# A transformer kernel: the first feed-forward stage spread over the tail slots of attention

### What does this kernel compute?

```python
x = x + attn_a(layernorm(x))   # differential attention: 16 heads, 2 causal softmax maps each
x = x + ffn(layernorm(x))      # F1
x = x + attn_b(layernorm(x))   # causal linear attention, 16 heads
x = x + ffn(layernorm(x))      # F2

# attn_a, per head:
attn = softmax(A1) - lam * softmax(A2)
O = attn @ V
O = O / sqrt(mean(O * O) + 1e-5) * rms_scale * 0.2
out = O @ Wo
# attn_b: q, k = elu(.) + 1; out = (q . cumsum(k v)) / (q . cumsum(k)); out @ Wo.T
# ffn: W1 = sum_k w_k A1_k @ B1_k (128 x 512), W2 likewise (512 x 128)
h = gelu(x @ W1); out = h @ W2
```

### Which lines change?

- On the tail slots, VectorE makes the copies of the products, of the outputs and of the columns, which ScalarE made, and the squares of the last two sequences; the last sequence's difference and normalising go from GpSimd to VectorE.
- F1's rows and columns go from ScalarE to VectorE (`feed_rows_vector`, `feed_columns_vector`), and read the moments themselves.
- F1's blocks 0 and 1 go up earlier: the transpose of block 0 in tail slot 4, its up-projections in slot 6, its gelu on ScalarE from slot 6, block 1 in slots 6 to 9. The last root (slot 12) stands between the gelus of blocks 1 and 2. Block 2's down-projection, and block 3, go among the slots 1 to 3 of linear attention.
- So that buffers don't clash, F1's tiles move out of the arena into room that is free by then (`qk_parts`, `a1T`), linear attention's tiles are laid out anew, and the last block uses other PSUM banks than the blocks before it.

```diff
-        TAIL = UPS + 1
+        TAIL_PV = L_PV - 1
         TAIL_OUT = L_OPT - UPS
...
+        def in_tail(it):
+            return it == UNITS // SLOTS
...
                 b = seq(it, j, L_NORM)
-                if (j - L_NORM) % UPS == 0 and live(b, SEQS):
+                if (j - L_NORM) % UPS == 0 and live(b, SEQS - 1):
                     pool.wait_ge(root, FIRST + b + 1)
...
                 n = unit(it, j, L_PV)
-                if live(n, UNITS):
+                if live(n, UNITS) and not in_tail(it):
...
             def squares(it, j):
                 b = seq(it, j, L_SQ)
-                if (j - L_SQ) % UPS == 0 and live(b, SEQS):
+                if (j - L_SQ) % UPS == 0 and live(b, SEQS - 2):
...
+            def copy_products(it, j):
+                n = unit(it, j, L_PV)
+                if live(n, UNITS):
+                    r = (j - L_PV) % 2
+                    dve.wait_ge(pv_done, n + 1)
+                    dve.wait_ge(ott_done, n - 1)
+                    nc.vector.tensor_copy(ot_sb[:, r, :], ps[:, O_BANK + r, 0:SEQ]).then_inc(ot_copied, 1)
+            def copy_outputs(it, j):
+                n = unit(it, j, L_OT)
+                if live(n, UNITS):
...
+                    nc.vector.tensor_copy(o_sb[:, v, :, UMAPS * u:UMAPS * u + UMAPS, :],
+                                          src[:, :, :, 0:DV + 1]).then_inc(o_copied, 1)
+                b = seq(it, j, L_OPT)
+                if (j - L_OPT) % UPS == 0 and live(b, SEQS):
+                    dve.wait_ge(nT_done, FIRST + b + 1)
+                    nc.vector.tensor_copy(oT.rearrange("p a b c -> p (a b c)"), ps[:, M_BANK, :])\
+                        .then_inc(oT_done, 1)
+            def last_differences():
+                b = SEQS - 1
+                num = o_sb[:, b % 2].rearrange("p t (h c) d -> p (t h) c d", c=2)
+                inv = rden.rearrange("p t (h c) -> p (t h) c", c=2)
+                dve.wait_ge(rden_done, b + 1)
+                dve.wait_ge(normed, FIRST + b)
+                nc.vector.tensor_tensor(rden2, rden.rearrange("p t (h c) -> p t h c", c=2)[:, :, :, 1],
+                                        lam[:].unsqueeze(1).to_broadcast([P, TPS, HEADS]),
+                                        op=ALU.mult).then_inc(post, 1)
+                nc.vector.tensor_tensor(o1.rearrange("p t h d -> p (t h) d"), num[:, :, 0, 0:DV],
+                                        inv[:, :, 0:1].to_broadcast([P, TPS * HEADS, DV]),
+                                        op=ALU.mult).then_inc(post, 1)
...
+            def tail_squares(it, j):
+                b = seq(it, j, L_SQ)
+                if (j - L_SQ) % UPS == 0 and live(b, SEQS):
+                    dve.wait_ge(post, FIRST + 4 * b + 4)
+                    dve.wait_ge(nT_done, FIRST + b)
+                    nc.vector.scalar_tensor_tensor(out=o_n.rearrange("p t h d -> p (t h d)"),
+                                                   in0=o1.rearrange("p t h d -> p (t h d)"), scalar=1.0 / DV,
+                                                   in1=o1.rearrange("p t h d -> p (t h d)"),
+                                                   op0=ALU.mult, op1=ALU.mult).then_inc(sq_done, 1)
+            def last_sequence(it, j):
+                b = seq(it, j, L_NORM)
+                if (j - L_NORM) % UPS == 0 and b == SEQS - 1:
+                    dve.wait_ge(root, FIRST + b + 1)
+                    nc.vector.tensor_tensor(
+                        o_n.rearrange("p t h d -> p (t h) d"), o1.rearrange("p t h d -> p (t h) d"),
+                        mrms.unsqueeze(2).to_broadcast([P, TPS * HEADS, DV]),
+                        op=ALU.mult).then_inc(normed, 1)
...
                 else:
                     shift_low(it, j)
+                    copy_products(it, j)
                     residual(it, j)
+                    copy_outputs(it, j)
+                    last_sequence(it, j)
+                    tail_squares(it, j)
                     mean_squares(it, j)
...
+                if b == SEQS - 1 and (j - L_DEN) % UPS == 0:
+                    last_differences()
...
-        hT, at = carve(at, (2, FCH, BT * P))
-        f_xn, at = carve(at, (2, BT, D))
-        f_xnT, at = carve(at, (2, BT * P))
-        feed_end = at
+        hT = qk_parts[:].rearrange("p u h c t -> p (u h c t)")[:, 0:4 * FCH * BT * P].bitcast(F32)\
+            .rearrange("p (k c t) -> p k c t", k=2, c=FCH)
+        feed_home = a1T[:].rearrange("p c d -> p (c d)").rearrange("p (u k t) -> p u k t", u=2, k=2)
+        f_xn, f_xnT = feed_home[:, 0].rearrange("p k (t d) -> p k t d", t=BT), feed_home[:, 1]
...
+        def columns_bank(S, k):
+            return k % 2 if S is F2 else 0 if k < BLOCKS - 1 else 7
+        def up_bank(S, k, c):
+            return 2 + c if S is F2 else 1 + c if k < BLOCKS - 1 else 3 + c
+        def down_bank(S, k):
+            return 6 + k % 2 if S is F2 else 5 + k % 2 if k < BLOCKS - 1 else 7
...
+        def feed_rows_vector(dve, S, k):
+            dve.wait_ge(S["rstd"], k + 1)
+            if k >= 2:
+                dve.wait_ge(S["xT"], k - 1)
+            for t in range(BT):
+                tile = BT * k + t
+                last = nc.vector.tensor_scalar(f_xn[:, k % 2, t, :], xs[:, tile, :], moments[:, tile, 0:1],
+                                               rstd[:, tile:tile + 1], op0=ALU.subtract, op1=ALU.mult)
+            last.then_inc(S["xn"], 1)
+        def feed_columns_vector(dve, S, k):
+            dve.wait_ge(S["xT"], k + 1)
+            if k >= 2:
+                dve.wait_ge(S["up"], FCH * (k - 1))
+            nc.vector.tensor_copy(f_xnT[:, k % 2, :], ps[:, columns_bank(S, k), :]).then_inc(S["xnT"], 1)
...
-            if k >= 2:
-                pe.wait_ge(S["xnT"], k - 1)
+            behind = 2 if S is F2 else 1
+            if k >= behind:
+                pe.wait_ge(S["xnT"], k + 1 - behind)
             for t in range(BT):
...
-        def feed_up_tensor(pe, S, k):
+        def feed_up_tensor(pe, S, k, chunks=range(FCH)):
             pe.wait_ge(S["xnT"], k + 1)
-            for c in range(FCH):
+            for c in chunks:
                 if k > 0:
                     pe.wait_ge(S["gelu"], FCH * (k - 1) + c + 1)
-                nc.tensor.matmul(ps[:, 2 + c, :], w1[:, c * P:(c + 1) * P], f_xnT[:, k % 2, :],
+                nc.tensor.matmul(ps[:, up_bank(S, k, c), :], w1[:, c * P:(c + 1) * P], f_xnT[:, k % 2, :],
...
-        at = feed_end
+        kv, at = carve(late_end, (2, TPS, E1, D))
+        prod, at = carve(at, (2, E1, D))
+        phi, at = carve(at, (2, TPS, 2 * D))
+        low, at = carve(0, (2, TPS, 2 * D))
         xn, at = carve(at, (2, TPS, D))
         xnT, at = carve(at, (2, TPS * P))
-        low, at = carve(at, (2, TPS, 2 * D))
-        phi, at = carve(at, (2, TPS, 2 * D))
         vb, at = carve(at, (2, TPS, D))
-        kv, at = carve(at, (2, TPS, E1, D))
-        prod, at = carve(at, (2, E1, D))
...
+                    if b == 0 and i < FCH:
+                        pe.wait_ge(F1["gelu"], FCH * (BLOCKS - 1) + i + 1)
...
                 def amid_attend(slot):
-                    if slot == TAIL - 3:
+                    if slot == 1:
                         act.wait_ge(mom2_done, FIRST + 2 * SPB * 3)
-                        block_log(act, F1, 0, 1, 2)
-                        block_rstd(act, F1, 0, 1, 2)
-                    if slot == TAIL - 2:
-                        feed_rows_scalar(act, F1, 0)
-                        feed_rows_scalar(act, F1, 1)
-                    if slot == TAIL - 1:
-                        feed_columns_scalar(act, F1, 0)
-                        feed_columns_scalar(act, F1, 1)
+                        block_log(act, F1, 0, 1)
+                        block_rstd(act, F1, 0, 1)
+                    if slot == 3:
+                        block_log(act, F1, 2)
+                        block_rstd(act, F1, 2)
+                    if slot == L_ROOT - UPS:
+                        load_log_exp(act)
+                    if slot == TAIL_PV - 1:
+                        for b in range(SEQS - PARTS, SEQS):
+                            act.wait_ge(parts_out[b % PARTS], 48 * (b // PARTS + 1))
                         load_table(act, ACT.Gelu_apprx_tanh)
-                    if slot == TAIL + 1:
                         feed_gelu_scalar(act, F1, 0)
-                        load_log_exp(act)
+                    if slot == TAIL_PV + 1:
+                        feed_gelu_scalar(act, F1, 1)
                     if slot == TAIL_OUT:
                         load_table(act, ACT.Gelu_apprx_tanh)
-                        feed_rows_scalar(act, F1, 2)
-                        feed_gelu_scalar(act, F1, 1)
-                        feed_columns_scalar(act, F1, 2)
-                    if slot == TAIL_OUT + 1:
                         feed_gelu_scalar(act, F1, 2)
                         load_log_exp(act)
+                        act.wait_ge(F1["mom"], 2)
+                        block_log(act, L, 0)
```

(149 more changed lines are left out.)

### Where does the old version spend its time?

How to read it: one execution, slowest core, us unless ns; L and a number is a source line. 1 busy time by engine, 2 the same in 40 slices (tenths; PEclk the granted TensorE clock), 3 DMA queues, 4 the chain that set the end, 5 groups by cost and what they waited for, 6 DMA issues and landing times.

```text
span 440.0 us, 10132 instructions
## 1 busy us (share of the span) xinstructions
PE 375.3 (85%) x3380; PEld 242.1 (55%) x3380; DVE 288.2 (65%) x952; ACT 255.0 (58%) x626; POOL 203.2 (46%) x324
## 2 busy tenths in 40 slices
PE   0699794697999888888888898886998999999996
PEld 0566593683555545455454555442785666664674
DVE  6686752268899787979888796011133989999210
ACT  3333341136788686877877687878367434453832
POOL 5232421003567575757657485824003687783000
PEclk9999998697999999999999999879899999999999
DMA  8889999940555454443524300000000000000011
GB/s 206 261 276 327 252 231 273 204 77 3 75 76 76 73 77 75 74 76 52 84 47 78 45 3 2 4 1 0 0 2 0 2 0 2 0 0 2 8 42 48
DMA packets 47348, 34.51 MB, mean 78 GB/s; under 512 B 20033, under 2 KB 41665, under 8 KB 47297
## 3 DMA queue, kind: packets, MB, share of 16 engines
q1 hardware_dynamic: 47296, 33.86, 36.7%
HBM read 25.20 MB, written 8.39 MB: 76 GB/s over the span
## 4 chain that ended last, share of the span: by engine, by line
PE 45%; DVE 17%; issue 11%; ACT 9%; SPq 8%; POOL 5%; DMA 4%; DVEq 0%; POOLq 0%
PE ps L1261 5%; PE ps L1081 5%; PE ps L1005 5%; DVE arena L1395 3%; SPq L407 3%; PE ps L1013 3%; PE ps L1000 3%; PE ps L1252 2%; DVE arena L1408 2%; PE ps L1127 2%; PE ps L1085 2%; ACT arena L1205 2%; DMA stacks<-arena 2%; PE ps L644 2%; PE ps L375 2%
## 5 line engine op out<-in xcount | busy, mean ns | idle before, releaser
L774 POOL TENSOR_SCALAR_AFFINE_SELECT arena<-arena 128x256 f32<-128x256 f32 (+1 forms) x192 | 90.2, 483 | 93.0 <-ACT arena L822 88.8
L822 ACT ACTIVATE arena<-ps 128x512 f32<-128x512 f32 x192 | 109.3, 604 | 27.8 <-PE ps L1039 26.8
L948 DVE TENSOR_REDUCE arena<-ps 128x4 f32<-128x1024 f32 x64 | 78.2, 1221 | 12.2 <-PE ps L1013 10.0
L941 DVE CUSTOM_DVE_ANT_0 ps<-ps,future 128x128 f32<-128x128 f32 x256 | 66.3, 320 | 16.3 <-PE ps L1000 16.2
L1039 PE MATMUL ps<-stacks 50*128 50x256 bf16 x256 | 51.3, 281 | 1.2 <-ACT arena L822 1.1
L1336 POOL TENSOR_TENSOR arena<-arena 128x1024 f32<-128x1024 f32 x16 | 34.2, 2134 | 34.2 <-DVE arena L1421 33.8
L1081 PE MATMUL ps<-arena,values 128*17 128x256 f32 x512 | 42.2, 403 | 0.0
L1005 PE MATMUL ps<-stacks 48*128 48x256 bf16 x256 | 40.3, 275 | 2.0 <-DVE arena L948 1.5
L472 POOL TENSOR_TENSOR qk_parts_sb<-qk_rest,qk_parts_sb 128x512 bf16<-128x512 f32 x16 | 19.0, 1209 | 41.3 <-DVE qk_parts_sb L557 41.3
L1464 PE MATMUL ps<-arena,upto 128*128 128x384 f32 x96 | 36.0, 487 | 0.0
L941 DVE DVE_READ_ACCUMULATOR2_ANT arena<- 128x1 f32 x256 | 35.8, 140 | 0.1
(11 more groups left out here) (128 smaller groups left out, 736.7 us busy)
## 6 DMA issues: line engine op xcount, KB each, us to landing
stacks<-qk_parts SPq DMA_DIRECT2D x96, 128.0 KB, 4.8
qk_parts<-qk_parts_sb SPq DMA_DIRECT2D x16, 384.0 KB, 5.0
arena<-in_L_ffn_fc_B_dram SPq DMA_DIRECT2D x4, 1024.0 KB, 7.6
arena<-in_L_ffn_fc_A_dram SPq DMA_DIRECT2D x16, 256.0 KB, 4.9
xs<-in_L_attn_a_X_dram SPq DMA_DIRECT2D x4, 256.0 KB, 4.1
qk_parts<-qk_parts_sb SPq DMA_DIRECT2D x8, 128.0 KB, 6.0
stacks<-arena SPq DMA_DIRECT2D x64, 4.0 KB
out_dram<-xs SPq DMA_DIRECT2D x4, 256.0 KB, 2.3
```

The source lines that it names most:

```text
L774: nc.gpsimd.affine_select(out=diag, in_=diag, compare_op=ALU.is_ge, fill=0.0, base=0, pattern=[[0, 2 if s < 2 else UMAPS], [1, P]], channe ...
L822: nc.scalar.activation(probs[:, r, s, :], ps[:, bank, :], ACT.Exp, scale=SCALE).then_inc(exp_done, 1)
L941: last = nc.vector.tensor_tensor_reduce(out=block, in0=block, in1=future[:], scale=1.0, scalar=LOWEST, op0=ALU.add, op1=ALU.max, accum_out ...
L948: nc.vector.tensor_reduce(out=rowmax[:, gs, 1, UMAPS * uu:UMAPS * (uu + 1)], in_=ps[:, S_BANK + 1:S_BANK + 3, :].rearrange("p b (m k) -> p ...
```

### How fast was the old version?

| | |
|---|---|
| median of three runs | 438.89 us |
| the profiled execution's own time | 441.73 us |
| its span on the core | 440.0 us |
| TensorE matmul busy | 375.3 us (85%) |
| VectorE busy | 288.2 us (65%) |
| ScalarE busy | 255.0 us (58%) |
| GpSimd busy | 203.2 us (46%) |
| mean granted TensorE clock | 0.96 |

### Faster or slower?

Run time went down by 1.5%.

The changed kernel took 432.09 us (median of 5, 430.92 to 437.41), the kernel before beside it 439.61 us (median of 5). The ratio is 0.9848, with a 95% interval of 0.9806 to 0.9890. On a second occasion the same two kernels gave 431.95 and 441.49 us, ratio 0.9773 (0.9705 to 0.9840). The profiled execution took 433.93 us with a span of 432.2 us. The medians take in all executions; the ratios leave out those that took over 1.5% more than the fastest of their kernel.

A forecast was written before the change was run, and what follows sets the result against it. TensorE was held to be bound by half clock during the last exponentials, then by waits, mainly behind ScalarE. Gains 7.6 + 1.7 + 2.5 less 2.4 left 9.4 us: 438.9 - 9.4 = 429.5 us, range 422 to 436.

The forecast's parts named there:

- 5.2 us for the idle time, net: TensorE's tail and linear part: 7.6 us of idle time filled, less 2.4 us for linear attention's early start.
- 4.2 us for the clock: TensorE's granted clock: about 1.7 us after the 4.3 us idle time, plus 2.5 us from the half-clock stretch.
- Idle time filled, 7.6 us: TensorE waits behind ScalarE, 4.3 us at block 2's rows, then 1.5 and 1.8 us later, are filled by moved projections.
- What the early start gives back, 2.4 us: First linear sequence starts early; its running sums wait once for GpSimd's products (2.13 us each): 2.4 us subtracted.
- The clock behind the hole, 1.7 us: After TensorE's 4.3 us idle time, 6.0 us of work at mean clock 0.72 returns to full clock: about 1.7 us gained.
- Half of the 5 us of the half-clock stretch, 2.5 us: During the last exponentials, 10 us at clock 0.50 cost 5 us; filled slots may shorten it: 2.5 us gained.
- The way to the other side: In tail slots, more in-order waits keep half clock through moved up-projections: about 443 us; chance 0.06 of slower by over 1%.

### Why was the prediction right in its sum and where its steps were off?

The forecast was 429.5 us, a gain of 9.4 us; the kernel took 432.09 us, 7.5 us less than the kernel before beside it, and 9.5 us less on a second occasion. The direction, the range and the main mechanism held; that the sum came so close is in part luck, as the terms below show.

**The main cause.** TensorE's idle time was filled by putting the feed-forward projections ahead of the last root: between the last exponential and the last attention residual it idled 6.6 us and idles 1.0 us. In the three traces with the blocks in their new places the clock stays at 1.00 there too. With the blocks in their new places and their rows and columns on VectorE, and the tail's copies, squares, last difference and last normalising left on their old engines, the kernel took 431.89 us against 441.3 us, ratio 0.9842 (0.9787 to 0.9896). Whether the places alone would do as well, with the blocks' rows and columns still on ScalarE, was not run. With only the tail work moved, and the blocks where they were, it took 434.13 us, ratio 0.9875 (0.9804 to 0.9946): that part gains by itself, though its one trace shows only 1.4 us of it after the last scores, where the blocks' new places show 5.8 us. With two traces of which neither has the half clock ahead of the last exponential, the stretch from the last scores to the end shrinks from 166.4 to 158.4 us. Of these 8.0 us TensorE's idle time gives 4.9 (by length less busy time: 166.40 - 148.58 = 17.8 before, 158.44 - 145.57 = 12.9 after) and its busy time 3.0 (148.58 to 145.57): it does the same matmuls, and the mean clock between the last exponential and the last residual rose from 0.89 to 1.00. The sum had 5.2 us for the idle time, net, and 4.2 us for the clock.

**Idle time filled, 7.6 us.** The step put three waits of TensorE as filled: 4.3 us ahead of block 2's transposes, which waited for rows that ScalarE made behind the last root, then 1.5 and 1.8 us later on. The first was right, and with smaller waits beside it gave 5.6 us. The 1.5 us were laid to ScalarE; 0.5 us of them was a wait for VectorE's residual. These 1.5 and 1.8 us were for the most part replaced, not filled: the stage from the last residual to the first running sum idles 2.1 us, after 2.6. Block 3's transposes start at 318.59, 0.1 us after VectorE has made its rows (317.37 to 318.49), and the up-projection at 321.65, 0.1 us after VectorE has copied the columns (to 321.54). The rows need the last attention residual's moments, and then ScalarE's roots, for which VectorE waited 0.60 us. VectorE came to that residual at 315.09, 1.5 us after its projection was done (312.51 to 313.57), since block 1's residual and moments stood ahead of it. The columns stand behind block 2's residual and moments (318.47 to 320.94).

**What the early start gives back, 2.4 us.** The size was right by luck, and the reason wrong. The prediction let the first running sums wait for GpSimd's products. They don't: the sums begin at 326.45, as the products of the first tile (321.96 to 324.32) are long done, and TensorE had spent the time in block 3's up-projection (321.65 to 325.32). What is lost stands later: the linear part idles 3.0 us after 0.9 (69.33 - 66.32 against 62.89 - 61.97). The two longest in its list of waits are new and make up the 2.1 us. In the first, TensorE waits for the rows of a later sequence: ScalarE had the roots at 343.1 us, but VectorE made the shift for them only by 348.8, behind sums, a residual and moments. In the second it waits for block 3's residual, which VectorE adds as soon as the projection is done:

```profile
PE ps L1599 <- ACT arena L1296: 1.3, 1, 1.3
PE ps L1588 <- DVE xs L1341: 0.8, 1, 0.8
```

**The clock behind the hole, 1.7 us.** Right. The down-projection behind the 4.3 us wait took 5.37 us and takes 3.73. With four matmuls of idle work in that hole, and nothing else changed, it took 3.74 us, and in all four traces that keep the hole the clock fell, so the hole is what brings that fall on.

**Half of the 5 us of the half-clock stretch, 2.5 us.** This was the weak term, since it took one execution for the rule, and it had the price wrong. The prediction laid 5 us to 10 us at half clock. From the first matmuls behind a 0.92 us wait to the same later group, that trace took 10.4 us, and a trace of the same kernel at full clock took 7.3 us. So the whole stretch costs 3.2 us, as at full clock TensorE waits in between for the other engines. It came in two of five traces with the blocks in their old places and in none of three with the new order; in a trace of before without it, the stage took 15.38 us, and after the change 15.33 us. The move of the copies off ScalarE gave nothing there. In the first pair of traces the term is worth 2.2 us in that stage and about 1 us behind it, in the second 0. What brings the stretch on stays open. Both traces that have it have a 0.92 us wait of TensorE shortly before, but a third has that wait and no stretch. With the squares of the last two sequences moved to VectorE, which took that wait away, the kernel still took 441.34 us at the median.

**The clock over many executions.** All 44 executions of the kernel before with a known clock have medians of 441.2 us and 0.959, the 10 of the changed one 432.0 us and 0.974. A straight line through each set gives 437.8 and 431.7 us at a clock of 0.975. So about 6 us are there at an equal clock, and some 3 us come with the clock. The last is an estimate from these fits, and only the fall at the hole has an experiment behind it. By the line of the kernel before, 0.015 of mean clock is 3.4 us, where 4 to 5 us were expected. Part of the clock is chance that no kernel here changes: up to the last scores, where all of them do the same, the eight traces take 267.8 to 273.8 us.

**The way to the other side** that was named, a half clock through the projections that were moved in, was seen in none of three traces with the new order.

The Trainium skill, page "TensorE: Matmul & The Clock Gate", section "What's actually happening", says that the array's clock has two states, 1.2 and 2.4 GHz, and that "activity releases the throttle". The traces agree as far as the hole goes: 0.72 mean clock over the 6 us behind 4.3 us of idle time, 1.00 once it was filled. They also show a fall that no such hole precedes: in the kernel with four matmuls of idle work in the hole, 10 us at 0.50 began after 2 us in which TensorE was busy for 1.90 (clock 0.93 in them); in the 2 us before those it was busy for 1.18.

### What carries over to other kernels?

Work that an engine can do early belongs in front of a chain of small dependent steps on other engines, not behind it: here one down- and one up-projection ahead of the last root's results took the place of a 4.3 us hole. When pieces are moved to a free engine, look at what stands ahead of them in its order; here both new waits at block 3 came from residuals and moments that VectorE had to finish first. And before a clock stretch enters a sum, see whether it is there in a second execution, and compare kernels at equal mean clock as well as by medians.

### What was not expected of the hardware?

- The kernel before, unchanged, ran between 435.0 and 445.5 us with mean clocks between 0.945 and 0.980, in one program, over two occasions. Its executions at 0.969 or above have a median of 437.8 us, those of the whole set 441.2.
- VectorE took longer while GpSimd worked. In the kernel after, the same four 128x128 rows took 2.46 us while GpSimd masked scores and made differences, and 1.12 us when it was idle; the squares took 1.07 us while it masked scores, and 0.68 us when it was idle:

```profile
279.02 1.35 POOL L779 TENSOR_SCALAR_AFFINE_SELECT arena<-arena 128x256 f32<-128x256 f32 x3
280.34 1.07 POOL L807 TENSOR_TENSOR arena<-arena 128x512 f32<-128x512 f32 x1
...
282.72 3.46 POOL L779 TENSOR_SCALAR_AFFINE_SELECT arena<-arena 128x256 f32<-128x256 f32 x7
...
279.04 2.46 DVE L1328 TENSOR_SCALAR a1T<-xs,moments,rstd 128x128 f32<-128x128 f32 x4
...
283.54 1.07 DVE L991 SCALAR_TENSOR_TENSOR arena<-arena 128x512 f32<-128x512 f32 x1
...
303.54 0.68 DVE L991 SCALAR_TENSOR_TENSOR arena<-arena 128x512 f32<-128x512 f32 x1
...
317.37 1.12 DVE L1328 TENSOR_SCALAR a1T<-xs,moments,rstd 128x128 f32<-128x128 f32 x4 [0.60 <-ACT rstd L1284]
```

The Trainium skill, page "SBUF — State Buffer", section "SBUF: two separate sides", says that VectorE and GpSimd share one pair of ports, which one of them holds for a whole instruction while the other is blocked; VectorE takes it in a two-port mode, or when it has two inputs in SBUF and GpSimd reads SBUF. The squares have two such inputs, and their 1.07 us beside 0.68 agree with that. Whether the rows ran in a two-port mode, and that it is a block and not a slower rate, no row here shows.
